# Row maxima of an attention kernel, reduced two heads at a time instead of four

## The chip, the cores and the metric

The kernel runs on one core of a Trainium2 chip. The metric is the device time of one execution in microseconds. The core has five engines that run side by side and meet only at semaphores: TensorE (PE, with its weight loads shown apart as PEld), VectorE (DVE), ScalarE (ACT), GpSimd (POOL) and SyncE (SP, which here only issues DMAs).

## The reference, cut to what matters

The program is a chain of four layers on x of shape (8, 256, 32, 32). Layers 0 and 1 are multi-head attention over 1024 positions with 8 heads of 32 channels, layer 2 is attention with one head, layer 3 is a whitening and colouring. The change touches layers 0 and 1 alone. Each of these two does, for every image:

```python
h = group_norm(x)                                   # 32 groups, per image
q, k, v = split(w_qkv @ h + b_qkv, 3)               # 8 heads x 32 channels x 1024 positions
attn = softmax(einsum('bhdi,bhdj->bhij', q, k) * scale, axis=-1)
x = x + w_out @ einsum('bhij,bhdj->bhid', attn, v) + b_out
```

The softmax needs, for every query i and head h, a number near the maximum of its 1024 scores, so that the exponential stays in range.

## The kernel before, in words

One image in one layer is a unit; there are 2 x 8 = 16 units. The first 15 are iterations of one hardware loop on each engine (`unit(u)` inside `Fori`), the last is written out behind it. The heads are worked in two groups s = 0, 1 of four heads (`HG = 4`), and a group in 16 steps. In a step, TensorE makes in this order: a *burst* of maxima work for a later group, the scores of two heads, the product of older probabilities with v (`attend`, L716 and L721), the scores of the other two heads (L704), and in some steps an *item*: a projection for v (steps 2, 3), for q and k (steps 9 to 12), the output projection (steps 5 to 8 of group 0), a transpose of the maxima (step 13). ScalarE takes the exponentials (L511), GpSimd adds halves of the probabilities (L437), VectorE does the residuals (L892), the splits of q and k into two 16-bit parts (L867, L874), the inversion of the softmax sums (L881, L883, L885) and the maxima (L849, L854, L861).

The maxima are made ahead of the scores. For a group, `burst` multiplies one block of 128 queries with half of the keys (512) for all four heads, from the high 16-bit parts of q and k alone. These are four matmuls with 32 rows each (one head has 32 channels, and the four heads lie on the four quarters of the array's rows), into `quad_ps`, four PSUM banks of 128 x 512, one bank for a head. `reduce_burst` on VectorE takes the maximum over the 512 keys of all four banks with one instruction (128 x 4 x 512 in, 128 x 4 out). 16 bursts make the maxima of a group; `group_maxima` joins them (L854), TensorE transposes them (L685), VectorE scales them (L861), and a DMA writes them as one more row of `q_stack`, so that the scores come out with the maximum subtracted. There is only one `quad_ps`: TensorE may write the next burst when VectorE has read the last one (`quad_free`), and VectorE may read when TensorE has written (`quad_full`). The next burst stands first in the next step, and the scores of that step are queued behind it on TensorE.

Ahead of the loop, a first part makes the maxima of the first unit with nothing else to do in between: 16 bursts of group 0, one behind another, and 3 of group 1. Four projections (L655 to L657) stand between them, behind the bursts 3, 6, 9 and 12; their results go to ScalarE (L517) and then to VectorE (`low_first`, L874), which stands in VectorE's order ahead of the maxima of the next burst. Behind the last of these, VectorE splits the second layer's weights (L897, L899) and a bias (L950, L952), for which TensorE waits (L764) before it enters the loop.

The order on each engine is written out by hand; nothing is planned by costs.

Of the kernel before, what the change touches and what calls it, by code (L numbers as in the profile page):

```python
# [19 lines left out]
AX = mybir.AxisListType  # L20

P = 128
# [4 lines left out]
HALF = 512  # L27
# [3 lines left out]
D = C // HEADS  # L31
HG = P // D
# [220 lines left out]
def multi_head_layers(nc, t, x_in, w_in, vec_in):  # L253

    X, vec, eps, gmat, ident = t["X"], t["vec"], t["eps"], t["gmat"], t["ident"]
    with ExitStack() as ctx:
        def sb(name, shape, dt):
            return ctx.enter_context(nc.sbuf_tensor(name, shape, dt))

        def sem(name):  # L260
            return ctx.enter_context(nc.semaphore(name))
# [7 lines left out]
        q_high = [sb(f"q_high{s}", [P, N], F16) for s in range(NG)]  # L269
        k_high = [sb(f"k_high{s}", [P, N], F16) for s in range(NG)]  # L270
# [16 lines left out]
        part_max = sb("part_max", [P, HG, JB, IH], F32)  # L287
# [9 lines left out]
        quad_ps = ctx.enter_context(nc.psum_tensor("quad_ps", [P, HG, HALF], F32))  # L297
# [24 lines left out]
        quad_full = sem("quad_full")  # L322
        quad_free = sem("quad_free")
# [288 lines left out]
        def _(pe):  # L612
# [74 lines left out]
            def burst(before, s, n):  # L687

                i, half = divmod(n, IH)
                if not isinstance(before, int) or before > 0:  # L690
                    pe.wait_ge(quad_free, before)
                for g in range(HG):
                    at = slice(g * D, (g + 1) * D)
                    last = nc.tensor.matmul(quad_ps[:, g, :], q_high[s][at, i * P:(i + 1) * P],  # L694
                                            k_high[s][at, half * HALF:(half + 1) * HALF], start=True, stop=True)
                last.then_inc(quad_full, 1)

            def scores(u, s, step, g):

# [46 lines left out]
            for n in range(BURSTS):  # L746
                burst(n, 0, n)
                if n in FIRST_QK_BURSTS:
                    i = FIRST_QK_BURSTS[n]
                    project(wait_first(8 + i), 0, (WQ, WK)[i // IH] + P, i % IH)  # L750
            transpose_max(wait_first(12), 0)
            pe.wait_ge(high_made, 4 * IH)
            for n in range(STEPS - BURST_STEP):
                burst(BURSTS + n, 1, n)
# [4 lines left out]
            for layer in range(MHA_LAYERS):  # L759
                for m in range(CB):  # L760
                    out = avs_ps[:, layer * CB + m:layer * CB + m + 1]
                    for k in range(CB):
# [3 lines left out]
                        last = nc.tensor.matmul(out, w2, bv_part[:, 0, layer, k:k + 1], start=False, stop=(k == CB - 1))  # L766
# [4 lines left out]
            for g in range(HG):  # L771
                at = slice(g * D, (g + 1) * D)
                nc.tensor.matmul(avs_ps[at, 0:QUARTER], v_keys[1][:, 0, at], probs[3][:, g, 0:QUARTER], start=True,
                                 stop=False, skip_group_check=True)
                last = nc.tensor.matmul(avs_ps[at, QUARTER:2 * QUARTER], ones[:], pair_sum[0][:, g, :], start=False,
                                        stop=False, skip_group_check=True)
# [3 lines left out]
            def unit(u):  # L780
                last = is_last(u)
                after, layer_out = (u + 1) % MHA_UNITS // B, (u + B - 1) // (2 * B)
                for s in range(NG):
# [3 lines left out]
                    for step in range(STEPS):  # L787
                        what = burst_of(s, step, last)
                        if what:
                            group, n = what  # L790
                            if step == BURST_STEP:

                                pe.wait_ge(high_made, high_count(u, s, 2))
                            if step == BURST_STEP + 1:
                                pe.wait_ge(high_made, high_count(u, s, 3))
                            burst(burst_count(u, s, step) - 1, group, n)
# [37 lines left out]
        def _(dve):  # L834
# [8 lines left out]
            def reduce_burst(count, n, maxima=None):  # L843

                i, half = divmod(n, IH)
                if maxima is not None:
                    dve.wait_ge(max_made, maxima)
                dve.wait_ge(quad_full, count)
                nc.vector.reduce_max(part_max[:, :, i, half], quad_ps[:], AX.X).then_inc(quad_free, 1)  # L849

            def group_maxima(count):

                dve.wait_ge(quad_free, count)
                nc.vector.reduce_max(row_max[:], part_max[:].rearrange("p g i h -> p (g i) h"), AX.X).then_inc(max_made, 1)  # L854

            def maxima_as_rows(bank, count, before):
# [84 lines left out]
            for n in range(BURSTS):  # L941
                reduce_burst(n + 1, n)
                if n in FIRST_QK_BURSTS:
                    low_first(1, FIRST_QK_BURSTS[n])
            group_maxima(BURSTS)
            maxima_as_rows(ring_ps[:, 12 % RING, :], 13, 0)
            for n in range(STEPS - BURST_STEP):
                reduce_burst(BURSTS + n + 1, n, 1 if n == 0 else None)
# [13 lines left out]
            def unit(u):  # L962
                last = is_last(u)
                after = (u + 1) % MHA_UNITS // B
                for s in range(NG):
                    for step in range(STEPS):
                        if step == BURST_STEP and not (last and s == NG - 1):
                            group_maxima(burst_count(u, s, step) - 1)
                        what = burst_of(s, step, last)
                        if what:  # L970
                            reduce_burst(burst_count(u, s, step), what[1], u * NG + (s + 2) if step == BURST_STEP else None)
# [1075 lines left out]
```

## Time and profile before

| | |
|---|---|
| median of 3 runs | 2805.68 us (2804.35 to 2806.93) |
| the profiled execution's own time | 2799.84 us |
| its span | 2798.1 us |
| first part, up to the loop | about 110 us |
| the 16 units of layers 0 and 1 | about 110 to 2020 us |
| layers 2 and 3 | the rest |
| busy in the span: PE, DVE, ACT, POOL | 90%, 72%, 58%, 62% |

A row of the timeline reads: start in us, duration in us, engine, line, operation, out<-in, shapes, xcount where equal instructions were merged, and in brackets the idle time of that engine before it and what ended it. A row of the waits reads: engine, tile and line that waited, what it waited for, the sum in us, how many times, the longest. In this trace the product of a burst has the line 694, its maxima the line 849.

### The profile page before, as it was taken

How to read it: one execution, taken by the hardware profiler on the slowest of the kernel's cores; microseconds unless marked ns; L12 is line 12 of the kernel's file. 1: busy time of each engine (PE TensorE's matmuls, PEld its weight loads, DVE VectorE, ACT ScalarE, POOL GpSimd, SP SyncE). 2: the span in 40 equal slices, each digit the busy share in tenths (PEclk: the TensorE clock that was granted, in tenths of full speed). 3: DMA queues.
4: the chain of work that ended last, by engine and by line, in shares of the span. 5: the costliest groups of instructions: out<-in, count | busy, mean ns of one | idle time of the engine just before them, and what ended most of it. 6: DMA issues, size and time to landing. Idle time of an engine off the chain costs nothing. (4 is left out here: it accounts for less than half of the span.)

```text
span 2798.1 us, 68946 instructions
## 1 busy us (share of the span) xinstructions
PE 2522.2 (90%) x25182; PEld 1336.1 (48%) x25182; DVE 2002.8 (72%) x2363; ACT 1610.1 (58%) x2858; POOL 1726.9 (62%) x1148
## 2 busy tenths in 40 slices
PE   3699999999999999999999999999978999996988
PEld 1244444444444444444444444444444544543986
DVE  5787878778787878878787877878626676663444
ACT  1366666666666666666666666666644556554202
POOL 3277767777776777777777777777773343332320
PEclk8799999999999999999999999999999999998989
DMA  4011111111111111111111111111102434445423
GB/s 173 24 25 25 24 25 37 29 31 24 25 24 25 28 26 43 24 25 24 25 24 25 43 25 29 24 25 24 39 1 44 81 74 79 83 76 123 102 62 120
DMA packets 211833, 125.32 MB, mean 45 GB/s; under 512 B 149696, under 2 KB 182464, under 8 KB 211136
## 3 DMA queue, kind: packets, MB, share of 16 engines
q1 hardware_dynamic: 211520, 120.94, 18.4%
q8 instruction: 222, 3.64, 0.6%
q14 instruction: 91, 0.75, 0.1%
HBM read 28.33 MB, written 8.39 MB: 13 GB/s over the span
## 5 line engine op out<-in xcount | busy, mean ns | idle before, releaser
L437 POOL TENSOR_TENSOR pair_sum<-probs 128x1024 f32<-128x1024 f32 x512 | 1212.5, 2368 | 551.6 <-ACT probs L511 551.6
L511 ACT ACTIVATE probs<-ring_ps 128x512 f32<-128x512 f32 x2048 | 1112.0, 600 | 600.3 <-PE ring_ps L704 596.0
L849 DVE TENSOR_REDUCE part_max<-quad_ps 128x4 f32<-128x2048 f32 x512 | 1169.5, 2284 | 225.6 <-PE quad_ps L694 220.7
L704 PE MATMUL ring_ps<-q_stack,k_stack 97*128 97x256 f16 x4096 | 642.7, 278 | 7.6 <-ACT probs L511 5.9
L716 PE MATMUL avs_ps<-probs,v_keys 128*32 128x256 f32 x8224 | 559.8, 390 | 2.2 <-POOL pair_sum L437 2.2
L704 PEld LDWEIGHTS ring_ps<-q_stack,k_stack 97*128 97x128 f16 x4096 | 306.4, 98 | 389.7 <-issue 221.1
L694 PE MATMUL quad_ps<-k_high,q_high 32*128 32x512 f16 x2048 | 208.4, 397 | 132.8 <-DVE part_max L849 91.8
L721 PE MATMUL avs_ps<-pair_sum,ones 128*32 128x256 f32 x4112 | 319.7, 383 | 0.0
L716 PEld LDWEIGHTS avs_ps<-probs,v_keys 128*32 128x32 f32 x8224 | 216.5, 110 | 204.5 <-issue 103.5
L1207 POOL TENSOR_TENSOR prob_part<-prob,prob_part 128x1024 f16<-128x1024 f32 x64 | 136.2, 2129 | 268.3 <-ACT prob_part L1261 268.3
L694 PEld LDWEIGHTS quad_ps<-k_high,q_high 32*128 32x128 f16 x2048 | 51.9, 91 | 283.6 <-DVE part_max L849 187.5
L1357 PE MATMUL s_ps<-hs_part,qs 128*128 128x512 f16 x768 | 176.1, 379 | 9.0 <-DVE X L1442 5.9
L721 PEld LDWEIGHTS avs_ps<-pair_sum,ones 128*32 128x32 f32 x4112 | 135.0, 111 | 91.4 <-issue 5.0
L1249 ACT ACTIVATE prob<-s_ps,s_neg_max 128x1024 f32<-128x1024 f32 x64 | 71.3, 1114 | 112.5 <-DVE s_neg_max L1530 112.5
L655 PE MATMUL ring_ps<-shared,W 128*128 128x512 f16 x256 | 100.4, 392 | 35.3 <-POOL shared L424 35.3
L1357 PEld LDWEIGHTS s_ps<-hs_part,qs 128*128 128x128 f16 x768 | 73.8, 98 | 98.8 <-ACT prob L1249 7.8
L881 DVE STREAM_TRANSPOSE turned_sum<-avs_sb 128x256 f32<-128x256 f32 x129 | 56.9, 441 | 89.1 <-ACT avs_sb L529 89.1
L1323 PE MATMUL item_ps<-probT,vs 128*128 128x512 f16 x272 | 104.3, 383 | 11.9 <-DMA probT<-prob_part 11.9
L529 ACT COPY avs_sb<-avs_ps 128x512 f32<-128x512 f32 x129 | 75.9, 589 | 66.1 <-PE avs_ps L721 66.1
L1254 ACT ACTIVATE prob<-prob,s_inv_sum 128x1024 f32<-128x1024 f32 x64 | 73.5, 1148 | 66.7 <-DVE s_inv_sum L1538 66.7
L1324 PE MATMUL item_ps<-probT,vs 128*128 128x512 f16 x272 | 104.2, 383 | 0.0
L1325 PE MATMUL item_ps<-probT,vs 128*128 128x512 f16 x272 | 104.1, 383 | 0.0
(262 smaller groups left out, 3312.7 us busy)
## 6 DMA issues: line engine op xcount, KB each, us to landing
q_stack<-q_high SPq DMA_DIRECT2D x256, 64.0 KB, 2.0
k_stack<-k_high SPq DMA_DIRECT2D x256, 64.0 KB, 2.0
style<-style_in SPq DMA_DIRECT2D x16, 1024.0 KB, 10.2
X<-x_in SPq DMA_DIRECT2D x8, 1024.0 KB, 15.6
q_stack<-q_low SPq DMA_DIRECT2D x128, 64.0 KB, 2.0
k_stack<-k_low SPq DMA_DIRECT2D x128, 64.0 KB, 2.0
out<-X SPq DMA_DIRECT2D x8, 1024.0 KB, 4.0
probs<-w_in SPq DMA_DIRECT2D x2, 1024.0 KB, 8.8
```

Source lines behind the costliest of these rows:

```text
L437: nc.gpsimd.tensor_tensor(pair_sum[step % 2][:], probs_of[:, :, 0:QUARTER], probs_of[:, :, QUARTER:2 * QUARTER], ALU.add).then_inc(add_don ...
L511: nc.scalar.activation(probs[step % 4][:, g, :], bank_of(s, step, g, is_last(u)), ACT.Exp, scale=HEAD_SCALE).then_inc(act_free, 1)
L694: last = nc.tensor.matmul(quad_ps[:, g, :], q_high[s][at, i * P:(i + 1) * P], k_high[s][at, half * HALF:(half + 1) * HALF], start=True, st ...
L704: last = nc.tensor.matmul(out[:, kb * QUARTER:(kb + 1) * QUARTER], k_stack[s][0:MAX_ROW + 1, g, j * P:(j + 1) * P], q_stack[s][0:MAX_ROW + ...
L716: nc.tensor.matmul(avs_ps[at, 0:QUARTER], v_keys[s][:, 2 * pair + kb, at], probs[step % 4][:, g, kb * QUARTER:(kb + 1) * QUARTER], start=( ...
L721: last = nc.tensor.matmul(avs_ps[g * D:(g + 1) * D, QUARTER:2 * QUARTER], ones[:], pair_sum[step % 2][:, g, :], start=False, stop=(pair == ...
L849: nc.vector.reduce_max(part_max[:, :, i, half], quad_ps[:], AX.X).then_inc(quad_free, 1)
L1207: nc.gpsimd.tensor_tensor(prob_part[i % 2][1][:], prob[i % 2][:], prob_part[i % 2][0][:], ALU.subtract).then_inc(prob_low, 1)
L1323: nc.tensor.matmul(out, v1, p1, start=(jb == 0), stop=False)
L1324: nc.tensor.matmul(out, v1, p2, start=False, stop=False)
L1325: last = nc.tensor.matmul(out, v2, p1, start=False, stop=(jb == JB - 1))
L1357: last = nc.tensor.matmul(s_ps[i % 2][:, half, :], q_part[e][qx][:, k, at], h_parts[e][kx][:, k, half * HALF:(half + 1) * HALF], start=(k ...
```

## The change

A burst and the pass over it are each made in two halves of two heads. TensorE waits for `quad_free` ahead of each half: the first half of a burst waits for VectorE's first half of the burst before, the second half for the second. VectorE waits for `quad_full` ahead of each of its two instructions, which now read 128 x 2 x 512. Each half adds one to its semaphore, so that every count doubles, in `group_maxima` too. The bursts' places in the order, the matmuls and the number of elements read stay as they were.

```diff
             def burst(before, s, n):
                 i, half = divmod(n, IH)
-                if not isinstance(before, int) or before > 0:
-                    pe.wait_ge(quad_free, before)
-                for g in range(HG):
-                    at = slice(g * D, (g + 1) * D)
-                    last = nc.tensor.matmul(quad_ps[:, g, :], q_high[s][at, i * P:(i + 1) * P],
-                                            k_high[s][at, half * HALF:(half + 1) * HALF], start=True, stop=True)
-                last.then_inc(quad_full, 1)
+                for pair in range(2):
+                    if not isinstance(before, int) or before > 0:
+                        pe.wait_ge(quad_free, before * 2 + pair - 1)
+                    for g in (2 * pair, 2 * pair + 1):
+                        at = slice(g * D, (g + 1) * D)
+                        last = nc.tensor.matmul(quad_ps[:, g, :], q_high[s][at, i * P:(i + 1) * P],
+                                                k_high[s][at, half * HALF:(half + 1) * HALF], start=True, stop=True)
+                    last.then_inc(quad_full, 1)
...
             def reduce_burst(count, n, maxima=None):
...
-                dve.wait_ge(quad_full, count)
-                nc.vector.reduce_max(part_max[:, :, i, half], quad_ps[:], AX.X).then_inc(quad_free, 1)
+                for pair in range(2):
+                    heads = slice(2 * pair, 2 * pair + 2)
+                    dve.wait_ge(quad_full, count * 2 + pair - 1)
+                    nc.vector.reduce_max(part_max[:, heads, i, half], quad_ps[:, heads, :], AX.X).then_inc(quad_free, 1)
 
             def group_maxima(count):
-                dve.wait_ge(quad_free, count)
+                dve.wait_ge(quad_free, count * 2)
                 nc.vector.reduce_max(row_max[:], part_max[:].rearrange("p g i h -> p (g i) h"), AX.X).then_inc(max_made, 1)
```

## Rows read from the trace of the kernel before

**Rows 1.** The page: busy us, share of the span and instructions of each engine.
```profile
PE 2522.2 (90%) x25182; PEld 1336.1 (48%) x25182; DVE 2002.8 (72%) x2363; ACT 1610.1 (58%) x2858; POOL 1726.9 (62%) x1148
```
**Rows 2.** Waits in the stretch 36 to 110 us, the first part.
```profile
PE quad_ps L694 <- DVE part_max L849: 36.8, 13, 4.9
```
**Rows 3.** Waits in the stretch 110 to 2020 us, the sixteen units.
```profile
PE quad_ps L694 <- DVE part_max L849: 55.0, 77, 1.2
PE quad_ps L694 <- DMA q_stack<-q_high: 41.0, 14, 3.2
```
**Rows 4.** Waits in the stretch 1000 to 1125 us, about one unit.
```profile
PE quad_ps L694 <- DVE part_max L849: 3.6, 5, 1.2
```
**Rows 5.** Timeline, 1042 to 1046 us, a step without an item.
```profile
1042.47 0.61 PE L704 MATMUL ring_ps<-q_stack,k_stack 97*128 97x256 f16 x4
...
1043.02 0.39 PE L694 MATMUL quad_ps<-k_high,q_high 32*128 32x512 f16 x4
1043.34 0.33 PEld L704 LDWEIGHTS ring_ps<-q_stack,k_stack 97*128 97x128 f16 x4 [0.23 <-issue]
...
1043.46 2.29 DVE L849 TENSOR_REDUCE part_max<-quad_ps 128x4 f32<-128x2048 f32 x1 [0.55 <-PE quad_ps L694]
...
1045.86 0.39 PE L694 MATMUL quad_ps<-k_high,q_high 32*128 32x512 f16 x4
```
**Rows 6.** Timeline, 1086 to 1097 us, steps 12 to 15 of a group.
```profile
1086.25 2.28 DVE L849 TENSOR_REDUCE part_max<-quad_ps 128x4 f32<-128x2048 f32 x1
...
1088.83 0.39 PE L694 MATMUL quad_ps<-k_high,q_high 32*128 32x512 f16 x4
...
1090.72 2.29 DVE L849 TENSOR_REDUCE part_max<-quad_ps 128x4 f32<-128x2048 f32 x1
...
1092.93 0.43 DVE L881 STREAM_TRANSPOSE turned_sum<-avs_sb 128x256 f32<-128x256 f32 x1
...
1093.07 0.39 PE L694 MATMUL quad_ps<-k_high,q_high 32*128 32x512 f16 x4 [1.22 <-DVE part_max L849]
...
1094.18 2.26 DVE L849 TENSOR_REDUCE part_max<-quad_ps 128x4 f32<-128x2048 f32 x1
...
1096.50 0.40 PE L694 MATMUL quad_ps<-k_high,q_high 32*128 32x512 f16 x4 [0.52 <-DVE part_max L849]
1096.83 0.33 PEld L704 LDWEIGHTS ring_ps<-q_stack,k_stack 97*128 97x128 f16 x4 [0.23 <-issue]
```
**Rows 7.** Timeline, 1064 to 1067 us, the fifth wait of the unit.
```profile
1066.57 0.39 PE L694 MATMUL quad_ps<-k_high,q_high 32*128 32x512 f16 x4 [0.16 <-DVE part_max L849]
```
**Rows 8.** Groups of VectorE, 110 to 2020 us: columns as on the page.
```profile
L849 DVE TENSOR_REDUCE part_max<-quad_ps 128x4 f32<-128x2048 f32 x493 | 1126.0, 2284 | 215.9 <-PE quad_ps L694 211.0
...
L840 DVE TENSOR_REDUCE gred<-ring_ps 128x6 f32<-128x24 f32 x15 | 2.7, 183 | 0.4
```
**Rows 9.** Timeline, 1020 to 1022 us, two instructions of VectorE back to back.
```profile
1020.96 0.75 DVE L874 SCALAR_TENSOR_TENSOR q_low<-ring_ps,qk_bias,q_high 128x512 f16<-128x512 f32 x1
1021.63 2.28 DVE L849 TENSOR_REDUCE part_max<-quad_ps 128x4 f32<-128x2048 f32 x1
```
**Rows 10.** Timeline, 53 to 108 us, the first part.
```profile
53.63 0.69 ACT L517 ACTIVATE q_high<-ring_ps,vec 128x512 f16<-128x512 f32 x1 [15.21 <-DMA k_stack<-k_high]
...
55.02 2.28 DVE L849 TENSOR_REDUCE part_max<-quad_ps 128x4 f32<-128x2048 f32 x1
...
58.03 2.29 DVE L849 TENSOR_REDUCE part_max<-quad_ps 128x4 f32<-128x2048 f32 x1 [0.72 <-PE quad_ps L694]
...
60.38 0.61 PE L694 MATMUL quad_ps<-k_high,q_high 32*128 32x512 f16 x4 [2.40 <-DVE part_max L849]
...
85.16 2.28 DVE L849 TENSOR_REDUCE part_max<-quad_ps 128x4 f32<-128x2048 f32 x1
...
91.18 2.29 DVE L849 TENSOR_REDUCE part_max<-quad_ps 128x4 f32<-128x2048 f32 x1 [0.72 <-PE quad_ps L694]
...
107.11 0.16 PE L764 MATMUL avs_ps<-bv_part,W 128*128 128x1 f16 x1 [6.22 <-DVE bv_part L952]
```

## The prediction

> **What bounds the kernel now.** I read the page first. TensorE is busy 90% of the span, VectorE 72%, the others about 60% [rows 1], so in layers 0 and 1 the question is where TensorE stands still, and whether VectorE makes it. The waits of TensorE by stretch answer that. In the sixteen units it waits for VectorE's pass over a burst (line 849) 77 times, 55.0 us in all [rows 3]; in one unit it is 5 times and 3.6 us [rows 4]. In the first part it waits 13 times, 36.8 us [rows 2]. So the change can reach at most some 90 us, and the timeline has to say what in these waits is the pass itself and what is the round trip between the engines.
>
> The timeline shows three patterns.
>
> *Waiting steps.* In step 13 VectorE is late with other work, so it starts its pass at 1090.72 although the burst has long been there; it ends at 1093.01, and TensorE starts the next burst at 1093.07, 0.06 later, after 1.22 us of idleness. The pass after that ends at 1096.44 and the burst starts at 1096.50, after 0.52 us [rows 6]. Two groups give four such waits in a unit; a fifth, of 0.16 us, stands in group 1 [rows 7]. 2 x 1.22 + 2 x 0.52 + 0.16 = 3.64 us, which is the unit's 3.6; with 15 units in the loop that is 75 waits and 54.6 of the 55.0 us. In none of them does VectorE wait for the burst that it reads: it comes late from its other work.
>
> *Tight steps.* A step without an item lasts from the burst at 1043.02 to the one at 1045.86, 2.84 us. VectorE's pass starts 0.44 after the burst and ends at 1045.75, 0.11 before the next burst [rows 5]. Of that the release takes 0.06 (above), so VectorE is in time by 0.05 us. In the unit from 1002 to 1125 us I count nine such steps.
>
> *The first part.* Here the two engines take turns: passes of 2.29 us with 0.72 us of VectorE's idleness between them [rows 10]. This is the only place where VectorE waits for a burst and TensorE in turn for VectorE.
>
> **The change part by part.** *Does the second wait shorten TensorE's waits?* No. TensorE takes its instructions in order; the second half of a burst waits for the second half of the pass before, and the scores are queued behind it. So TensorE goes on when the whole pass has ended, as before. Only the first half of the burst is done earlier, and only VectorE can use that, where it would otherwise wait for the burst.
>
> *What does VectorE's pass cost now?* One instruction over 2048 elements takes 2.284 us in the mean and up to 2.29, one of the same kind over 24 elements, also from PSUM, 0.183 [rows 8]. A line through both gives 1.041 ns an element and 0.16 us fixed, so a half (1024 elements) takes 2.29 - 1024 x 0.00104 = 1.22 us. Two of them would be 0.155 us longer than one, if nothing overlapped. But an instruction that finds its data ready starts 0.08 before its forerunner's end: the pass at 1021.63 behind one that ends at 1021.71 [rows 9], the transpose at 1092.93 behind the pass that ends at 1093.01 [rows 6]; and such a pass is 0.01 to 0.04 shorter itself (2.28, 2.25 against 2.29) [rows 6, 9]. So the extra is 0.155 - 0.08 - 0.01 = 0.06 us, with bounds of 0.03 (all of the overlap and the shortening) and 0.155 (none); below nothing it cannot be, since the elements stay and an instruction is added. I take 0.06, since both rows are VectorE's own back-to-back pairs.
>
> The Trainium skill, "VectorE: DVE Perf Modes", section on the TRN2 errata, counts 120 cycles at 0.96 GHz for each instruction that reads PSUM, on top of its elements, and says that many small tiles pay the fixed part each time; an estimate by it is 0.125 us more for a burst, and the whole sum below would come out at about +14 us instead. The overlap of 0.08 in the rows speaks for less.
>
> *Waiting steps:* each waits for a whole pass, which now ends 0.06 later: 75 x 0.06 = **+4.5 us**. Nothing takes it back, since VectorE's late work there (splits, inversion) hangs on TensorE and shifts along.
>
> *Tight steps:* the second half of the burst is released 0.06 later than now and had 0.05 to spare, so it comes 0.01 late. In the step after, VectorE starts from the first half at its old time while TensorE is 0.01 behind, so that step pays nothing; of the nine steps, in five runs, six pay. 15 x 6 x 0.01 = **+0.9 us**.
>
> *All other steps* have an item or come behind one, and there the pass is done by 0.3 us or more before the next burst (1088.53 before 1088.83 [rows 6], the shortest of them); 0.06 is hidden by that, and if the extra were above 0.24 these steps would pay too.
>
> *TensorE's own side.* Each burst gets a second wait and its count. Where a queue is ahead of the array this costs nothing: two score tiles, each with a wait of its own, run as four matmuls in 0.61 us, which at a mean near 0.28 is one every 0.11 us [rows 5] and leaves little room for a pause at the second wait. Where the loop turns there is no queue: TensorE stands still 41.0 us over 14 turns [rows 3], and its first burst is issued as it is decoded. There I bound the cost by 0 and by 0.33 us, a whole burst's slot (1043.02 to 1043.34) [rows 5], and take a quarter of it as an estimate: 15 x 0.08 = **+1.2 us**.
>
> *The first part.* It begins at a fixed time: ScalarE's result for the first `low_first` comes at 53.63, behind 15.21 us of waiting for DMA [rows 10]. From there, VectorE no longer waits between passes: a release and a half burst take no more than the 0.72 us of idleness that a whole one leaves now, less than the 1.14 (1.22 - 0.08) that the other half keeps it busy. From the pass at 55.02 to the release of the burst at 60.38 it is 5.36 us [rows 10]; after, three halves at 1.14, one at 1.21 and 0.06: 4.69, so 0.67 less. The projection behind that burst, and with it all that follows, shifts along. There are three such cycles (bursts 4 to 6, 7 to 9, 10 to 12): 2.0 us. The bursts 13 to 15 take from 85.16 to 93.47, 8.31 us [rows 10], and the bursts 16 to 18 repeat that pattern; after, 5 x 1.14 + 1.21 = 6.91 each: 1.4 less, twice. Together **-4.8 us**, and TensorE waits for the end of this chain: 6.22 us before line 764 at 107.11 [rows 10].
>
> **Sum:** 4.5 + 0.9 + 1.2 - 4.8 = +1.8 us. It is made on an execution of 2799.84 us (span 2798.1), which is 5.84 us, 0.2%, below the median of the runs, 2805.68; as a difference I lay it on the median: **2807.5 us**. What a measurement can tell from no change is about 0.2%, 5.6 us.
>
> **The rivals.**
>
> *B, each half pays its whole fixed part* (slower). The overlap fails between two passes, each with its own wait. Price 0.155 us a burst: 75 x 0.155 = 11.6 in the waiting steps; the tight steps are 0.105 late, 90 x 0.105 = 9.5; the turns 1.2; the first part gains 3 x 0.41 + 2 x 0.98 = 3.2 only. Sum +19, 2825 us. It leaves "no change" when the extra passes about 0.09 us. For it: no row shows two passes over `quad_ps` back to back. Against it: the 0.08 of rows 6 and 9.
>
> *C, the second half of the burst starts behind a gap on TensorE* (slower). The four matmuls of a burst run side by side on four quarters of the array and take the time of one (0.39 us for four) [rows 5]. If the wait between the pairs opens a gap, each of the 418 bursts that do not wait (493 less 75) [rows 8] pays it: at 0.06 us, a release's time, +25, so with the sum 2832; from 0.01 us on it decides the sign. Against it: rows 5's scores.
>
> *D, the waiting bursts get cheaper* (faster). When the wait ends only two matmuls are left. If that halved the burst's slot of 0.33 us (1096.50 to 1096.83) [rows 6], 75 x 0.16 = 12 us would go: -10, 2795.5 us. Against it: four side by side take no longer than one, so two should not be shorter, and the slot after a wait (0.33) equals the slot without one.
>
> *E, TensorE's waits end with the first half*, as one may read the change: nearly all of the 55 us would go, about 2752. The order in TensorE's queue speaks against it.
>
> **How the numbers follow.** Forecast 0.62, B 0.17, C 0.08, D 0.11, E 0.02. The forecast's own range is 2803 to 2813 (0.03 to 0.1 us of extra, the turns at 0 to 0.33). Faster by over 0.2%: most of D, E and a little of the forecast, 0.14; slower: B, C and 0.05 of the forecast, 0.30; within: 0.56. The range reaches from half-way into D to B: 2798 to 2826.
>
> **What would show it.** Two instructions of 128 x 2 x 512 at 1.22 us each, the second starting 1.14 after the first (B: 1.22). In the units, TensorE's waits for line 849 slightly above 55 us, still 5 in a unit, the first of them 1.28 us; tight steps at 2.85 us. In the first part, VectorE without idleness between passes, line 764 at about 102.3 us. A burst's four matmuls still within 0.40 us in steps that do not wait (C: longer). I am wrong if the unit's length changes by more than about 1 us, or if the first part ends less than 3 us earlier.

## The result and the profile after

The changed kernel takes 2791.93 us (median of 22 runs, 2783.27 to 2798.65). The kernel before, timed again beside it, takes 2800.14 us (22 runs, 2785.19 to 2806.93), so the three runs shown ahead of the prediction lay in the upper part of its spread. The ratio is 0.9976, 95% interval 0.9965 to 0.9987: 6.7 us faster by the ratio (3.6 to 9.8; the medians lie 8.2 us apart), where +1.8 us was forecast. The profiled executions differ by 8.5 us (spans 2798.1 and 2789.6).

Most of what the prediction worked out is there to be read. First the first part, VectorE's timeline in the changed kernel and the first of TensorE's matmuls that end this part (start, duration, engine, line, operation; merged neighbours have an xcount):

```profile
53.05 0.75 DVE L877 SCALAR_TENSOR_TENSOR q_low<-ring_ps,vec,q_high 128x512 f16<-128x512 f32 x1 [5.01 <-ACT q_high L517]
53.72 6.87 DVE L852 TENSOR_REDUCE part_max<-quad_ps 128x2 f32<-128x1024 f32 x6
62.43 0.75 DVE L877 SCALAR_TENSOR_TENSOR q_low<-ring_ps,vec,q_high 128x512 f16<-128x512 f32 x1 [1.83 <-ACT q_high L517]
...
81.84 6.87 DVE L852 TENSOR_REDUCE part_max<-quad_ps 128x2 f32<-128x1024 f32 x6
88.75 0.22 DVE L857 TENSOR_REDUCE row_max<-part_max 128x32 f32<-128x64 f32 x1
...
100.89 0.16 PE L765 MATMUL avs_ps<-bv_part,W 128*128 128x1 f16 x1 [5.48 <-DVE bv_part L955]
```

Six half passes stand back to back without idleness in 6.87 us, where three whole ones with two pauses of 0.72 took 8.31 [rows 10]. From the first `low_first` to this matmul it is 47.8 us instead of 52.8.

Then the units. The waits of TensorE from 110 to 2010 us in the changed kernel (us, times, longest):

```profile
PE quad_ps L695 <- DVE part_max L852: 35.6, 90, 0.7
PE ring_ps L655 <- POOL shared L424: 24.9, 15, 1.7
PE quad_ps L695 <- DMA q_stack<-q_high: 21.8, 8, 3.0
PE quad_ps L695 <- issue: 14.5, 6, 2.5
```

The first row seems to say that a third of the 55.0 us of [rows 3] is gone. It is not, as the timeline of two waiting steps shows (TensorE and VectorE of the changed kernel):

```profile
1080.21 0.21 DVE L857 TENSOR_REDUCE row_max<-part_max 128x32 f32<-128x64 f32 x1
1080.56 2.36 DVE L852 TENSOR_REDUCE part_max<-quad_ps 128x2 f32<-128x1024 f32 x2
1081.84 0.39 PE L695 MATMUL quad_ps<-k_high,q_high 32*128 32x512 f16 x2 [0.17 <-DVE part_max L852]
1082.97 0.39 PE L695 MATMUL quad_ps<-k_high,q_high 32*128 32x512 f16 x2 [0.74 <-DVE part_max L852]
1083.29 0.61 PE L705 MATMUL ring_ps<-q_stack,k_stack 97*128 97x256 f16 x4
...
1086.46 0.39 PE L695 MATMUL quad_ps<-k_high,q_high 32*128 32x512 f16 x2 [0.27 <-DVE part_max L852]
1086.78 0.61 PE L705 MATMUL ring_ps<-q_stack,k_stack 97*128 97x256 f16 x4
```

The first half of the burst is done inside the wait: 0.17 idle + 0.39 busy + 0.74 idle = 1.30 us, where one wait of 1.22 stood [rows 6]. The scores come when the whole pass has ended, 0.08 later than before. Idle time was renamed busy time, which is also most of why the page now has TensorE at 91% instead of 90% [rows 1].

What fell are the two last rows: TensorE's stops where the loop turns, 36.3 us in 14 turns against 41.0 [rows 3]. The DMA that one of them names is not what holds TensorE. The transfers that this burst needs have all landed some 37 us or more before it; those that land in the stop belong to the next group, begin 2.1 us into it in every turn, and are named when the stop is long enough for one to land (in the thirteen profiles of looped kernels the 118 stops from 2.61 us on, and none of the 64 up to 2.60). And behind a turn something stands that [rows 3] doesn't show. Three turns of the changed kernel, TensorE's timeline:

```profile
228.62 0.40 PE L695 MATMUL quad_ps<-k_high,q_high 32*128 32x512 f16 x4 [2.69 <-DMA q_stack<-q_high]
231.47 0.40 PE L695 MATMUL quad_ps<-k_high,q_high 32*128 32x512 f16 x4
...
969.42 0.40 PE L695 MATMUL quad_ps<-k_high,q_high 32*128 32x512 f16 x4 [2.37 <-issue]
...
972.27 0.39 PE L695 MATMUL quad_ps<-k_high,q_high 32*128 32x512 f16 x4
...
1092.00 0.61 PE L695 MATMUL quad_ps<-k_high,q_high 32*128 32x512 f16 x4 [2.63 <-DMA q_stack<-q_high]
...
1097.20 0.61 PE L695 MATMUL quad_ps<-k_high,q_high 32*128 32x512 f16 x4
```

and its stretches around the last two of them (busy us of PE, PEld, DVE, ACT, POOL; then the granted clock, DMA share, GB/s):

```profile
968.00:972.00 4.00, 2.58 (x35) 1.34 (x36) 2.15 (x2) 1.08 (x2) 2.34 (x1) 1.00 0.26 63
972.00:976.00 4.00, 3.91 (x47) 1.67 (x45) 3.13 (x5) 3.28 (x7) 2.36 (x1) 1.00 0.46 109
1088.00:1092.00 4.00, 1.37 (x20) 0.57 (x13) 0.67 (x1) 1.69 (x4) 3.50 (x3) 0.90 0.09 23
1092.00:1096.00 4.00, 4.00 (x32) 1.53 (x32) 2.36 (x2) 1.08 (x2) 0.77 (x1) 0.50 0.38 88
1096.00:1100.00 4.00, 4.00 (x42) 1.74 (x39) 2.15 (x2) 2.17 (x4) 1.87 (x1) 0.74 0.42 98
```

Behind the turn at 1092 the clock is granted at 0.50, the lower level of 1.2 GHz, and the first step lasts 5.20 us. Behind those at 228 and 969 it stays at 1.00, which is 2.4 GHz, and the step lasts 2.85. The stop before it does not decide this alone: 2.69 us left the clock up, 2.63 did not.

The difference of the two profiled executions, by parts (us; a step runs from the start of a burst's last matmul to that of the next burst; the two groups make steps 0 to 31 of a unit, a turn's stop is in step 31, and step 0 is the one behind it):

| | before | after | difference | forecast |
|---|---|---|---|---|
| up to the first `low_first` | 54.4 | 53.1 | -1.3 | 0 |
| first part | 52.8 | 47.8 | -4.9 | -4.8 |
| steps 1 to 30 of 15 units | 1709.1 | 1714.4 | +5.3 | +5.4 |
| steps 31 with the turns | 84.7 | 80.0 | -4.7 | |
| steps 0 | 64.3 | 60.3 | -4.0 | +1.2 with the turns |
| behind the loop | 829.9 | 831.0 | +1.1 | 0 |

So the edits cost and gave what was worked out, +0.4 us together, and the turns gave 8.7 us that no edit had aimed at. Are they a merit of the halves?

### The profile page after: what moved, and what is told of

Read it like the earlier page. It is cut to its first block and busy times, and to the rows that moved or that the text cites. A ratio compares the mean times of both kernels' runs of the same rounds, so it can differ in the third digit from the quotient of the medians.

```text
span 2789.6 us, 69458 instructions
## 1 busy us (share of the span) xinstructions
PE 2545.5 (91%) x25182; PEld 1338.1 (48%) x25182; DVE 2029.8 (73%) x2875; ACT 1610.2 (58%) x2858; POOL 1725.3 (62%) x1148
## 5 line engine op out<-in xcount | busy, mean ns | idle before, releaser
L852 DVE TENSOR_REDUCE part_max<-quad_ps 128x2 f32<-128x1024 f32 x1024 | 1198.7, 1215 | 199.3 <-PE quad_ps L695 194.1
L695 PE MATMUL quad_ps<-k_high,q_high 32*128 32x512 f16 x2048 | 243.7, 397 | 97.2 <-DVE part_max L852 60.8
L1210 POOL TENSOR_TENSOR prob_part<-prob,prob_part 128x1024 f16<-128x1024 f32 x64 | 136.2, 2128 | 274.6 <-ACT prob_part L1264 274.6
L695 PEld LDWEIGHTS quad_ps<-k_high,q_high 32*128 32x128 f16 x2048 | 59.7, 91 | 272.6 <-DVE part_max L852 164.8
## 6 DMA issues: line engine op xcount, KB each, us to landing
style<-style_in SPq DMA_DIRECT2D x16, 1024.0 KB, 10.4
```

Of the source, the lines that this page charges most:

```text
L852: nc.vector.reduce_max(part_max[:, heads, i, half], quad_ps[:, heads, :], AX.X).then_inc(quad_free, 1)
L1210: nc.gpsimd.tensor_tensor(prob_part[i % 2][1][:], prob[i % 2][:], prob_part[i % 2][0][:], ALU.subtract).then_inc(prob_low, 1)
```

## The experiments

**The change in parts.** Halves in the first part alone (in the loop whole bursts and passes, which count two), halves in the loop alone, and halves on TensorE alone.

```diff
# e1_first_part, and the reverse condition in e2_loop_only
-            def burst(before, s, n):
+            def burst(before, s, n, first=False):
...
+                if first:
+                    for pair in range(2):
...
+                else:
+                    pe.wait_ge(quad_free, before * 2)
+                    for g in range(HG):
...
+                    last.then_inc(quad_full, 2)
# e3_pe_halves: TensorE as in the change, VectorE whole
+                dve.wait_ge(quad_full, count * 2)
+                nc.vector.reduce_max(part_max[:, :, i, half], quad_ps[:], AX.X).then_inc(quad_free, 2)
```

> Halves in the first part alone; in the loop each burst and each pass is whole again, as before. If the first part is where the gain of the change lies, its 19 bursts run from the first split (low_first) to line 764 about 4.9 us faster than before, the waits of the loop are those of before (5 in a unit, 1.22, 0.52 and 0.16 us, 55 us in all), and the time is 5 us below before, or 10 us below if the turns of the loop (TensorE idle 2.93 us each before, 2.59 after) are shorter here too. The rival, that the loop gains and the first part does not matter, expects no change here.

> Halves in the loop alone; the first part is whole, as before. If the halves of the loop only lengthen the five waits (0.08, 0.06, 0.06, 0.08, 0.06 us more in a unit, 5.1 us in all) and the shorter turns come from something else, this is 5 us above before. If the halves in the loop shorten its turns, TensorE's idle time at each turn is about 2.6 us instead of 2.93 and the time is equal to before within 2 us. The rival that the loop gains as a whole expects 3 us or more below before.

> TensorE's bursts stay in halves with their two waits, VectorE makes each pass whole. TensorE's instructions are those of the change, one for one. Nothing can start earlier, so the first part is as long as before and the five waits are those of before. If the shorter turns of the loop come with TensorE's instructions, the turns are 2.6 us here too and the time is about 5 us below before; if they come with VectorE's halves, the turns are 2.9 us and the time is that of before. If the second wait of a burst costs TensorE anything, every step is longer.

Measured: 2789.08 (ratio 0.9955, 0.9939 to 0.9972), 2791.34 (0.9968, 0.9954 to 0.9983) and 2793.93 us (0.9969, 0.9958 to 0.9981). All three are faster by 9 to 13 us, though two of them lack the first part's gain. What all three share is the doubled counts. In the profiles the first part is 47.8 us with halves on both sides and 53.3 without, and steps 1 to 30 are 3.6, 4.1 and 5.1 us longer than before. So the halves gain in the first part and cost in the loop, and each kernel is faster than these two say. But e1 and e3 have whole passes in the loop and were expected to keep the waits of before, and they are longer too: step 13 of each group by 0.08 us, the tight steps by 0.02 (e1) and 0.045 us (e3), of which the step behind each run of them gives one back. That goes with the doubled counts and not with half passes; e9 below, with whole passes and single counts, has none of it. In e3:

```profile
1087.21 0.21 DVE L855 TENSOR_REDUCE row_max<-part_max 128x32 f32<-128x64 f32 x1
1087.62 2.29 DVE L850 TENSOR_REDUCE part_max<-quad_ps 128x4 f32<-128x2048 f32 x1 [0.20 <-DVE row_max L855]
```

The pass starts 0.41 us behind the start of `row_max`, where the kernel before has 0.33; the changed kernel, above, 0.35.

**The kernel before profiled again.**

> The kernel before, profiled a second time. If the turns' length belongs to the kernel, TensorE's idle time at a turn is again 2.9 us on average; if it is chance, it differs from 2.93 by some tenths. The steps right after a turn, which are 2.85 or up to 5.2 us long by TensorE's clock, fall differently, and the sum of the unit lengths moves by several us with them.

Measured: 2796.5 us. The lengths of steps 1 to 30 are those of the first profile within 0.01 us each, and the fifteen steps 0 sum to 64.4 us (64.3 in the first profile), while the stops at the turns sum to 38.2 us instead of 41.0. So the stops differ between executions of one kernel.

**Work added to the kernel before.** One score matmul of each unit is done again, 3 or 16 times.

```diff
-                    last = nc.tensor.matmul(out[:, kb * QUARTER:(kb + 1) * QUARTER],
+                    for again in range(1 + (3 if (s, step, g, kb) == (0, 3, 3, 1) else 0)):
+                        last = nc.tensor.matmul(out[:, kb * QUARTER:(kb + 1) * QUARTER],
...
```

> The kernel before, with one score matmul of 256 columns made three times more in step 3 of group 0 of every unit (the same result, written again). It adds 3 x 0.107 = 0.32 us of pure work to a unit, as much as the halves of the loop do: 5 us in 16 units. If time is only work, this is 5 us above before. If the gain of the change in the loop comes from where the turns fall against TensorE's clock, and so from the length of a unit alone, the steps right after the turns fall at the slow clock less often, and the time is below before by several us although work was added.

> The same with the matmul made sixteen times more: 1.71 us a unit, 27 us in 16 units. If time is only work: 27 us above before. If the length of a unit shifts the turns against the clock, the sum of the steps after the turns differs from before's 64 us in either direction, and the time is not 27 us above before but some us beside that.

Measured: with three, 2791.71 us, ratio 0.9966 (0.9951 to 0.9982): 9.5 us faster with 5 us more work. With sixteen, 2810.81 us, 1.0037 (1.0021 to 1.0053): +10 us for +26 us of work. No halves, no doubled counts, no gain in the first part, and the time is 15 us below what the added work says. So neither the halves nor the counts are needed for it.

**The turns taken away.** The fifteen units are written out on all five engines, in the kernel before and in the changed one.

```diff
-            with pe.Fori(0, MHA_UNITS - 1) as u:
+            for u in range(MHA_UNITS - 1):
# the same on the other four engines
```

> The kernel before with its 15 units written out one behind another instead of a hardware loop, so that there are no turns. TensorE's 14 idle stretches of 2.9 us go (41 us), and with them the clock has no idle stretch to fall in: the steps 0, now 64 us for 15, become 15 x 2.85 = 43 us, 21 us less. Together about 60 us below before, 2740 us, if the instructions of straight code come in time; if fetching them slows every unit, less or nothing of it.

> The changed kernel with its units written out in the same way. Without turns, only the mechanisms that the prediction counted are left between it and the unrolled kernel before: -4.9 us in the first part and +5 us in the waits. So its time equals that of the unrolled kernel before within 2 us. If the halves gain in the loop by themselves, it is 5 us or more below it.

Measured: the kernel before 2727.32 us (2726.09 to 2728.64), ratio 0.9741 (0.9722 to 0.9761); the changed kernel 2755.08 us, 0.9835 (0.9813 to 0.9856). The turns with what hangs on them are worth 73 us of the kernel before, and without them its spread is 2.6 us instead of some 20. But the changed kernel is 28 us behind, where the price and the gain of the halves (measured below) say -1.6. The steps of its units put it in one place: step 4 of group 1 lasts 1.64 us longer in every unit. There VectorE's and GpSimd's timeline reads:

```profile
304.86 0.15 DVE L910 COPY gn_norm<-vec 128x2 f32<-128x2 f32 x1
304.87 2.38 POOL L437 TENSOR_TENSOR pair_sum<-probs 128x1024 f32<-128x1024 f32 x1 [1.01 <-ACT probs L511]
304.92 2.35 DVE L911 COPY gn_norm<-vec 128x2 f32<-128x2 f32 x1
307.18 0.14 DVE L912 COPY gn_norm<-eps 128x1 f32<-128x1 f32 x1
307.25 4.60 DVE L852 TENSOR_REDUCE part_max<-quad_ps 128x2 f32<-128x1024 f32 x4
```

and its group of such copies, and that of the kernel before written out (busy us, mean ns):

```profile
L911 DVE COPY gn_norm<-vec 128x2 f32<-128x2 f32 x17 | 36.2, 2129 | 0.0
```

```profile
L908 DVE COPY gn_norm<-vec 128x2 f32<-128x2 f32 x17 | 3.6, 210 | 0.0
```

A copy of two elements takes 2.35 us, until GpSimd's add, begun 0.05 us ahead of it, has ended. VectorE's pass is late by that much, and TensorE with 1.64 us of it. In the kernel before, written out, the add begins 0.05 us behind the first copy instead of together with it, and no copy is held up:

```profile
307.64 0.15 DVE L907 COPY gn_norm<-vec 128x2 f32<-128x2 f32 x1
307.69 2.40 POOL L437 TENSOR_TENSOR pair_sum<-probs 128x1024 f32<-128x1024 f32 x1 [1.01 <-ACT probs L511]
307.70 0.17 DVE L908 COPY gn_norm<-vec 128x2 f32<-128x2 f32 x1
```

The Trainium skill, "SBUF — State Buffer", section "Who interferes with whom", says that copies of VectorE in a two-port mode and GpSimd's instructions exclude each other for a whole instruction, whichever is first, and that a `tensor_reduce` never contends. So:

```diff
# e11_unrolled_reduce: the changed kernel written out
-                nc.vector.tensor_copy(gn["norm"][:, 0:2], vec[:, layer, GAMMA, :])
+                nc.vector.tensor_reduce(gn["norm"][:, 0:2], vec[:, layer, GAMMA, :].unsqueeze(2), AX.X, ALU.max)
# the same for the copies of BETA and eps
```

> The changed kernel with its units written out, with the three small copies into gn_norm made as reductions over one element. Theory (a copy of VectorE is held up behind GpSimd's add, which takes 2.2 us, and a reduction is not): step 4 of group 1 lasts 2.85 us instead of 4.49, 15 times 1.64 = 24.6 us less than the changed kernel written out with copies (2755.1), so 2730.5 us. Against the kernel before written out (2727.3) there then remain the first part, -4.9, and the loop's waiting steps, +5 to +8. Rival (the reduction is held up as well): 2755 us; rival (the add is what is late, whatever VectorE does): a group-1 step of over 4 us with the small reductions at 0.2 us or less.

Measured: 2723.96 us (2723.03 to 2724.45), 31 us less than with copies; that run was on another chip, but the fifteen units of the two profiles differ by 30.7 us. The group in its profile, with the add at the same moment (301.67) as the reductions (301.67 to 301.93):

```profile
L911 DVE TENSOR_REDUCE gn_norm<-vec 128x2 f32<-128x2 f32 x17 | 2.5, 145 | 0.0
```

The trace agrees with the page: the copies are held up, the reductions are not. The time also came out 6.5 us below the expectation: 1.64 us were counted for the stall in each unit, but four units had another stall of 1.29 us with it, and these fell from 122.12 to 119.20, the others from 120.83.

**Halves in the first part alone, with the loop exactly as before** (single counts), in the loop and written out.

```diff
+                else:
+                    if not isinstance(before, int) or before > 0:
+                        pe.wait_ge(quad_free, before + BURSTS_FIRST)
...
+                    dve.wait_ge(quad_full, count + BURSTS_FIRST)
```

> Halves only in the first part; the loop's bursts and passes are whole, with one count a burst as before (the first part's counts are added to the constant). Theory (halves earn their gain in the first part alone, the turns of the loop are chance): the first part ends 4.9 us earlier, steps 1 to 30 of a unit last as before within 0.05 us a unit, the turns stand still between 2.5 and 3.0 us each; the time is the one before less 4.9, by up to 5 us either way for the turns. Rival (halves in the loop make the turns cheaper): the turns stay at 2.9 us and the fifteen first steps at 64 us, so the gain is 4.9 us and not more.

> Halves only in the first part, and the fifteen units of the loop written out one behind the other, so that there is no turn. Theory (the first part's gain is real and stands by itself): 2727.3 us, the time of the kernel before with its units written out, less 4.9: 2722.4 us, units of 118.98 us as there. Rival (what the first part gains is eaten up further on, by a wait for data in the first unit): 2727 us.

Measured: in the loop 2787.12 us (2775.52 to 2796.93), ratio 0.9966 (0.9946 to 0.9986); written out 2720.92 us (2712.89 to 2721.21), 0.9730 (0.9703 to 0.9757), the fastest kernel here and better than both kernels of this case. The kernel before written out took 6.4 us more, on another chip; in the two profiles the first part is 5.0 us of it. In the loop, steps 1 to 30 are as before (1709.1 us). TensorE's bursts at the start of two neighbouring units, in e10 and in e11:

```profile
938.25 0.40 PE L704 MATMUL quad_ps<-k_high,q_high 32*128 32x512 f16 x4
...
1057.23 0.40 PE L704 MATMUL quad_ps<-k_high,q_high 32*128 32x512 f16 x4
```

```profile
940.13 0.39 PE L695 MATMUL quad_ps<-k_high,q_high 32*128 32x512 f16 x4
...
1059.33 0.39 PE L695 MATMUL quad_ps<-k_high,q_high 32*128 32x512 f16 x4
```

118.98 us a unit with whole passes, 119.20 with halves: 15 x 0.22 = 3.3 us, and the two kernels, timed side by side, are 3.0 us apart. That is the price of the halves with their doubled counts in the units (e11 has the small reductions besides), and 4.9 us is the gain in the first part. Both together are a gain of 1.6 us; measured, the changed kernel written out with reductions is 3.4 us below the kernel before written out (2727.32, on another chip), 1.7 us above it if the ratios are compared. Without turns the change as a whole is worth nothing that can be told.

**The changed kernel profiled again.**

> The changed kernel a second time, for a second profile. Theory (what the turns cost differs from one execution to the next): steps 1 to 30 of the units and the first part as in the first profile within 0.1 us, the idle time at the fourteen turns (36.3 us there) and the fifteen steps after them (60.3 us) different by some us. Rival (halves fix the turns): both within 1 us of the first profile.

Measured: 2798.1 us. TensorE's waits in its units:

```profile
PE quad_ps L695 <- DVE part_max L852: 35.6, 90, 0.7
PE ring_ps L655 <- POOL shared L424: 24.9, 15, 1.7
PE quad_ps L695 <- DMA q_stack<-q_high: 23.3, 8, 3.2
PE quad_ps L695 <- issue: 14.7, 6, 2.5
```

The first row is the same to the tenth; the turns stop 38.0 us and the fifteen steps 0 last 63.3. Half of the 8.7 us is gone in this execution. Steps 1 to 30 are 0.7 us longer than in its first profile, 0.6 of it in the steps 1: behind a step 0 of 5.20 us, step 1 too takes 3.1 to 3.4 us instead of 2.85.

**What moves the turns.** Added work again, once and eight times in the kernel before, three times in the changed one (edit as above).

> The kernel before with one score matmul of each unit done twice: 0.11 us more work in a unit, 1.7 us in all. Theory (the length of the unit decides what the turns cost): the time moves by something else than +1.7 us, by more than 4 us, as it did with three (+5 of work, 9.5 us less measured). Rival (halves or chance): +1.7 us, within 3 us of it.

> The kernel before with one score matmul of each unit done nine times: 0.86 us more work in a unit, 13.7 us in all. Theory (the length of the unit decides what the turns cost): with three the time came out 14 us below what the work says, with sixteen 17 us below; here 10 to 17 us below it, so between -4 and +4 us. Rival (halves or chance): +13.7 us.

> The changed kernel with one score matmul of each unit done four times: 0.32 us more work in a unit than the changed kernel, 5.1 us in all. Theory (only the length counts): the unit is then as long as in the kernel before with six such matmuls, and the time lies between the kernel before with three and with eight, less 4.9 for the first part. Rival (the halves make the turns cheaper): the time is the changed kernel's plus 5.1 us, 2797 us.

Measured: 2795.35 us, ratio 0.9977 (0.9958 to 0.9997); 2803.56 us, 1.0009 (0.9993 to 1.0026); 2788.32 us, 0.9952 (0.9939 to 0.9966). The first is 8 us below its work, but with an interval of 5.5 us either way; the second lies in the range expected by the length, -4 to +4 us; the third, 13.4 us below the kernel before, at the edge of its range (2.4 to 14.4 below). By its ratio the third is 6.7 us below the changed kernel, although it does 4 us more; the two intervals overlap.

All looped kernels together. "Edits" is the first part and steps 1 to 30 of the kernel's profile less those of the kernel before, "measured" the ratio's distance from one times the median of before, "left over" the rest. It holds more than the turns: the time up to the first `low_first` (53.1 to 55.3 us in the profiles) and layers 2 and 3 (828.1 to 834.6) are in it too. The last two columns are from the profile of one execution alone; the very last has the sum of its 14 stops and, in brackets, in how many of the turns another transfer of instructions stands just ahead of the stop (see the last section).

| | unit longer by | edits | measured | left over | steps 31 and 0 | stops |
|---|---|---|---|---|---|---|
| before | | | | | 149.1, 146.3 | 41.0 (14), 38.2 (11) |
| e9 first part only | 0.00 | -5.0 | -9.5 +- 5.6 | -4.5 | 140.8 | 35.7 (0) |
| e13, one matmul more | 0.11 | +1.6 | -6.4 +- 5.5 | -8.0 | 140.5 | 35.9 (0) |
| e1 first part, count of two | 0.24 | -1.4 | -12.6 +- 4.6 | -11.2 | 141.3 | 39.2 (12) |
| e2 halves in the loop | 0.27 | +4.7 | -9.0 +- 4.1 | -13.7 | 130.8 | 37.5 (6) |
| e3 halves on TensorE | 0.34 | +5.7 | -8.7 +- 3.2 | -14.4 | 136.2 | 38.9 (12) |
| the change | 0.35 | +0.4 | -6.7 +- 3.1 | -7.1 | 140.3, 144.9 | 36.3 (3), 38.0 (5) |
| e5, three more | 0.35 | +5.2 | -9.5 +- 4.3 | -14.7 | 143.6 | 37.1 (0) |
| e15, change and three more | 0.63 | +4.6 | -13.4 +- 3.8 | -18.0 | 131.9 | 36.5 (0) |
| e14, eight more | 0.95 | +14.1 | +2.5 +- 4.6 | -11.6 | 140.2 | 36.7 (0) |
| e6, sixteen more | 1.73 | +26.0 | +10.4 +- 4.5 | -15.6 | 137.3 | 36.3 (0) |

In every kernel whose unit is longer 7 to 18 us are left over, with halves or without; in e9, which leaves the unit alone, -4.5 +- 5.6, which may be nothing. Four of them (e5, e6, e13, e14) do nothing but add matmuls in one step of TensorE, so halves are not needed for cheaper turns. That the length of the unit is what does it is not shown. Added work also moves where the instructions lie that come after it, and no run changes that alone. In its profile e9, with steps as long as before, has turns 8.3 and 5.5 us below those of the two profiles of before. And the change, e3 and e5 have units equally long, with -7.1, -14.4 and -14.7 left over. A shorter unit was not tried. The stops are explained in part by the transfers of instructions (last section). For the steps behind them it was not found why they are cheaper than before: the profiles show that the clock falls behind some turns and not behind others, not what picks them. A single profile shows only part of the difference, as one execution is a small sample of it.

## Why the prediction was right or wrong

*The pass in halves, +0.06 us: right.* Two half passes take 2.35 to 2.36 us, one whole 2.28 to 2.29; the mean of a half is 1.215 us (1.22 forecast), and six in 6.87 (6.91 forecast). Rival B's price of 0.155 didn't come. The 120 cycles of the Trainium skill ("VectorE: DVE Perf Modes", section on the TRN2 errata), which the prediction turned into an estimate of 0.125 us a burst, are nearly twice what the rows show, 0.065 to 0.075.

*Waiting steps, +4.5 us: right in size, with one term that was not seen.* They are 0.08, 0.06, 0.06, 0.08 and 0.06 us longer in a unit, 0.34 in all and 5.1 us in fifteen units. In the first of each group 0.02 is VectorE's later start behind `row_max` (0.35 against 0.33 us), not the pass. In e3, with whole passes, that start alone costs the 0.08. The long TensorE wait lasts 1.30 us (1.28 forecast), but in two pieces with the half burst between them. So the sign named for it, waits slightly above 55 us and 5 in a unit, did not come (35.6 us in 90).

*Tight steps, +0.9 us: too high.* They last 2.846 us as before, in the median over the units; the 0.01 us by which the second half was to be late did not appear.

*The first part, -4.8 us: right,* -4.9 in the profiled execution, and the same in each of the seven others that have halves there. Its start is not fixed, as the prediction has it: in the 17 profiles the first `low_first` comes between 53.05 and 55.30 us, which is 1.3 us of the difference between the first two.

*The turns, +1.2 us: the step that failed.* The prediction read their 41.0 us as a stop of fixed length at which a burst of two waits costs 0.08 more, and put the step behind them at nothing. In fact a turn costs TensorE 2.3 to 3.2 us of standing still and then, in most turns, up to 2.35 us more in the step behind it, at the lower clock; both differ from execution to execution and from kernel to kernel. In the profiles this term was 8.7 us the other way (4.1 with the second profile of the change). In the runs it is what the edits leave of the measured -6.7: -6.7 + 4.9 - 5.3 = -7.1 us. Where it comes from is known in part: the stops go with the transfers of instructions, and why the clock falls behind fewer turns stays open. The timeline and the table of waits could have shown that it is no fixed cost: 14 waits of "up to 3.2" are not one cost, and steps behind a turn of 2.85 and of 5.20 us stood beside each other in the timeline of before.

*The base and the range.* Another 5.5 us of the distance to the forecast of 2807.5 is its base: 2805.68 was the median of three runs, 2800.14 that of 22. And the forecast's own range, 2803 to 2813, does not go as far up as its terms: 0.1 us of extra and 0.33 at the turns sum to +12.7 us, 2818.

*Rivals.* C's gap between the pairs didn't come: at the full clock the four matmuls stand as one group of 0.39 to 0.40 us in every step that doesn't wait. D's shorter slot didn't either (1082.97 to 1083.29, 0.32 us, for two, against 0.33 for four), and E's end at the first half is refuted by the 1.30 us. The sign of D, faster, came from the turns, which none of the rivals names. Nor did the prediction's own signs of error go off: the first part kept its 4.9 us, and the mean unit of the profile is 0.2 us shorter, far below the 1 us named there. With fifteen units that sign would have let 15 us pass.

## What to carry to other kernels

Before an edit of a few microseconds in a loop's body is judged, read what the loop's turns cost and how far they differ between executions of the same kernel: here edits that changed the unit by 0.1 to 0.4 us came with turns cheaper by more than the edit was worth. Time such an edit with the loop written out as well, where the spread was 1.4 to 9.4 us instead of 20, and read that profile too: written out, the changed kernel at first met a collision of 28 us that is not there in the loop. An engine's wait that gets shorter in a table of waits need not be a gain: look whether work was only moved into the wait while what follows still starts at the old time.

## What the runs showed that was not expected

*A turn of the loop costs about 5 us here.* Written out, the unit of the kernel before is 118.98 us against some 124, and its time falls by 2.6%. In the profiles the turns' stops are 41 us of that, the steps behind them 20, and steps 1 to 30 the other 10 (4.7 of it in step 9, the rest in steps 1, 2, 5, 14 and 30).

*The stop follows a transfer of instructions.* The traces hold the DMA packets, those of instructions too. In all 182 turns of the thirteen profiles of looped kernels one such transfer of 16 KB begins between 0.51 us before TensorE's stop and 0.22 us into it, and the burst that ends the stop comes 1.65 to 2.02 us after the transfer's end (correlation of this end with the length of the stop: 0.96). In a turn of the kernel before it runs from 974.78 to 976.63, and the burst comes at 978.33, after a stop of 3.16 us; in one of the changed kernel from 966.65 to 967.61, with the burst at 969.42, after 2.37 us. Where another transfer of instructions has ended within 1.2 us before the stop, as in 14 and 11 of the 14 turns in the two profiles of the kernel before, the stop is 2.86 us in the mean (63 turns), elsewhere 2.58 (119). e9, whose steps are as long as before, has none of these turns, so it is not the unit's length that decides it. Written out, there are fewer transfers; the kernel before and the same written out (packets, MB, share of 16 engines):

```profile
q8 instruction: 222, 3.64, 0.6%
```

```profile
q8 instruction: 186, 3.05, 0.5%
```

The Trainium skill, "Runtime: NRT & Kernel Launch", section "Instruction fetch mechanics", says that a taken branch breaks the sequential fetch of instructions and stalls where its target has to be fetched. The transfers at the turns agree with that. For which engine a transfer is, the trace does not tell, and no run changes the transfers alone.

*Time and clock go together.* In the 75 runs of the kernel before made beside the experiments, the mean granted clock is between 0.963 and 0.972 and the time between 2784.7 and 2806.9 us, with a correlation of -0.93. Most of the spread of this kernel goes with the clock; which of the two moves the other, the correlation does not show.

*A copy of two elements can take 2.35 us* on VectorE, when an add on GpSimd begins 0.05 us before it; 15 times in the changed kernel written out. There the add begins within 0.01 us of the first copy. Where it begins 0.04 us or more behind it, in the kernel before written out and in both looped kernels, the same copies took some 0.16 us. So this is a matter of 0.05 us in when they come, and it can meet any edit that moves VectorE there.
